# Moving two of four exps to the head of the next slot, and VectorE's low parts behind the first row minimum

## The edit

On ScalarE a slot began with the evictions and ended in: exp 0, exp 1, copy 2, exp 2, copy 3, exp 3. Now exps 2 and 3 of a quad are the first work of the next slot, ahead of the evictions, and the slot ends in: exp 0, copy 2, exp 1, copy 3. The high part of the context moves from the end of a slot to the next one, behind its evictions. On VectorE the low parts of the tile and of the context, which stood ahead of the masking, stand behind the first row minimum; in slot 14 that of the tile stays ahead. At the end of a chain the two last exps are taken first in the turn-over.

```diff
--- before.py
+++ after.py
@@ -1050,12 +1050,10 @@
             def attention_slot(u, s):
                 opens = u in OPENS
                 base = NG * body_of(u)
-                if s and tiles_in(u, s - 1)[0]:
-                    tile_low(tiles_in(u, s - 1)[0])
-                if s == 2 and not opens:
-                    context_low(base - 1)
-                if s in (10, 14):
-                    context_low(base + (s - 6) // TT)
+                amid, late = tiles_in(u, s - 1) if s else (None, None)
+                urgent = s == 14
+                if amid and urgent:
+                    tile_low(amid)
                 if not opens and OUT_AT < s <= OUT_AT + TT:
                     add_residual(("o", u - 1, s - OUT_AT - 1))
                 if KINDS[u // B] != "keys":
@@ -1063,8 +1061,14 @@
                 if s % TT == 0 and not (opens and s == 0):
                     invert(base + s // TT - 1)
                 row_minimum(u, s, 0)
-                if s and tiles_in(u, s - 1)[1]:
-                    tile_low(tiles_in(u, s - 1)[1])
+                if amid and not urgent:
+                    tile_low(amid)
+                if late:
+                    tile_low(late)
+                if s == 2 and not opens:
+                    context_low(base - 1)
+                if s in (10, 14):
+                    context_low(base + (s - 6) // TT)
                 if s % TT == 1 and not (opens and s == 1):
                     normalise(base + s // TT - 1)
                 if s == CTX_AT:
@@ -1236,11 +1240,15 @@
                 base = NG * body_of(u)
                 amid, late = tiles_in(u, s)
                 if not opening:
+                    exponent(G * quad - 2)
+                    exponent(G * quad - 1)
                     for key in jobs_in(u, s - 1) if s else jobs_in(u - 1, QUADS - 1):
                         if key[0] != "o":
                             evict(key)
                 if s == CTX_AT:
                     context_high(base)
+                if s % TT == 2 and s != 6 and not (u in OPENS and s == 2):
+                    context_high(base + s // TT - 1)
                 for piece in highs_in(u, s):
                     weight_high(piece)
                 if not opening:
@@ -1249,24 +1257,22 @@
                 if amid:
                     stage(amid)
                 exponent(G * quad)
+                if not opening:
+                    copy_item(G * (quad - 1) + 2)
                 exponent(G * quad + 1)
                 if not opening:
-                    copy_item(G * (quad - 1) + 2)
-                exponent(G * quad + 2)
-                if not opening:
                     copy_item(G * (quad - 1) + 3)
-                exponent(G * quad + 3)
                 if s % TT == 0 and not opening:
                     copy_reciprocals(base + s // TT - 1)
                 if late:
                     stage(late)
-                if s % TT == 1 and s != 5 and not (u in OPENS and s == 1):
-                    context_high(base + s // TT - 1)
 
             def turn_over(u):
                 end = QUADS * (body_of(u) + 1)
                 group = NG * (body_of(u) + 1) - 1
                 n = u + 1
+                exponent(G * end - 2)
+                exponent(G * end - 1)
                 for g in range(G):
                     copy_item(G * (end - 1) + g)
                     hidden(n, g)
```

## The computation

```python
def attention(q, k, v, mask):
    scores = jnp.einsum('bhqd,bhkd->bhqk', q, k) / jnp.sqrt(jnp.float32(HD))
    scores = scores * mask - 10000.0 * (1.0 - mask)
    probs = jax.nn.softmax(scores, axis=-1)
    return jnp.einsum('bhqk,bhkd->bhqd', probs, v)
...
ctx = merge_heads(attention(split_heads(q), split_heads(k), split_heads(v), ltor_mask))
attn_out = ctx @ w_ao + b_ao
x = hidden_states + attn_out
...
mlp_out = gelu(ln_out @ w1 + b1) @ w2 + b2
```

## Where the time went without the edit

| | |
|---|---|
| time, median of 3 runs | 2372.2 us (2370.07 to 2375.2) |
| time of the profiled execution | 2370.36 us |
| span of the profiled execution | 2368.6 us |
| TensorE busy, of the span | 2156.4 us, 91% |
| ScalarE busy | 1490.6 us, 63% |
| VectorE busy | 1295.2 us, 55% |
| GpSimd busy | 781.6 us, 33% |
| from 320 to 450 us (first chain), 130 us | TensorE 121.28, ScalarE 103.68, VectorE 102.01 us |
| from 1620 to 1750 us (second chain), 130 us | TensorE 124.59, ScalarE 105.91, VectorE 62.72 us |
| granted TensorE clock, mean of the span | 0.985 |

### One profiled run, no edit

The page is one execution under the profiler, slowest core; times in us unless marked ns, Lnnn a source line. Parts: engine busy times, 40 slices in busy tenths (PEclk is TensorE's granted clock), DMA queues, the critical chain, the costliest instruction groups (busy, mean ns, idle before and its releaser), DMA issues.

```text
span 2368.6 us, 44136 instructions
## 1 busy us (share of the span) xinstructions
PE 2156.4 (91%) x16897; PEld 1612.5 (68%) x16897; DVE 1295.2 (55%) x2433; ACT 1490.6 (63%) x3396; POOL 781.6 (33%) x729
## 2 busy tenths in 40 slices
PE   5899999989899999879987999999999979998899
PEld 3566666666666666658776887667676747777787
DVE  4777787887878787853332324454545453233231
ACT  4877778887877778862332325888878884233331
POOL 3312121171423223344454325140404154345430
PEclk9999999999999999989998999999999999999999
DMA  4001011021111111212123114010101031132211
GB/s 156 10 1 55 1 35 48 22 70 49 64 41 46 41 46 46 80 42 89 54 72 111 58 70 168 6 51 19 56 19 56 27 96 45 64 106 89 72 58 49
DMA packets 73719, 135.55 MB, mean 57 GB/s; under 512 B 8252, under 2 KB 8872, under 8 KB 73512
## 3 DMA queue, kind: packets, MB, share of 16 engines
q1 hardware_dynamic: 71784, 129.59, 16.5%
q10 hardware_dynamic: 1728, 3.15, 0.4%
HBM read 103.34 MB, written 29.36 MB: 56 GB/s over the span
## 4 chain that ended last, share of the span: by engine, by line
PE 59%; ACT 17%; DVE 8%; POOL 7%; issue 7%; DMA 1%; SPq 0%; ACTq 0%; POOLq 0%; DVEq 0%
PE psum L731 13%; PE psum L732 12%; PE psum L733 12%; PE psum L834 9%; ACT probs L1189 8%; PE psum L872 5%; PE psum L857 5%; ACT pT L1183 4%; DVE probs L998 3%; POOL xin L592 3%; ACT xin L1158 3%; DVE probs L1020 2%; PE psum L826 2%; POOL res L614 1%; PE psum L842 1%
## 5 line engine op out<-in xcount | busy, mean ns | idle before, releaser
L1183 ACT ACTIVATE pT<-psum 128x512 f32<-128x512 f32 x768 | 453.4, 593 | 215.8 <-PE psum L834 214.7
L1189 ACT ACTIVATE probs<-probs,rowmin 128x512 f32<-128x512 f32 x768 | 549.4, 718 | 45.4 <-DVE rowmin L1020 44.4
L834 PE MATMUL psum<-ident,probs 128*128 128x128 f32 x3072 | 471.6, 277 | 31.3 <-ACT xin L1158 29.4
L834 PEld LDWEIGHTS psum<-ident,probs 128*128 128x128 f32 x3072 | 361.3, 141 | 147.9 <-issue 87.2
L998 DVE SCALAR_TENSOR_TENSOR probs<-psum,mask 128x2048 f32<-128x2048 f32 x128 | 293.1, 2290 | 133.1 <-PE psum L857 133.1
L1020 DVE CUSTOM_DVE_ANT_0 probs<-probs,maskadd 128x512 f32<-128x512 f32 x512 | 359.4, 750 | 3.3
L1224 ACT ACTIVATE probs<-psum,vecs 128x512 f32<-128x512 f32 x128 | 88.3, 690 | 413.9 <-PE psum L733 413.8
L872 PEld LDWEIGHTS psum<-pT,v_sb 128*32 128x32 f32 x6144 | 158.9, 110 | 204.8 <-ACT pT L1183 146.0
L606 POOL COPY rspread<-rinv 128x512 f32<-128x512 f32 x48 | 40.1, 835 | 672.5 <-DVE rinv L1029 672.5
L872 PE MATMUL psum<-pT,v_sb 128*32 128x128 f32 x6144 | 210.4, 278 | 54.4 <-ACT pT L1183 54.3
L1047 DVE TENSOR_TENSOR hT_lo<-probs,hT_hi 128x512 fp32r<-128x512 f32 x128 | 94.5, 739 | 279.8 <-ACT hT_hi L1231 279.4
(11 more groups left out here) (78 smaller groups left out, 3747.9 us busy)
## 6 DMA issues: line engine op xcount, KB each, us to landing
resid<-res SPq DMA_DIRECT2D x96, 256.0 KB, 2.0
xin<-resid SPq DMA_DIRECT2D x96, 256.0 KB, 3.3
res<-resid SPq DMA_DIRECT2D x96, 256.0 KB, 4.7
xin<-in_ctx SPq DMA_DIRECT2D x32, 256.0 KB, 4.4
w_raw<-in_L_xattn_w SPq DMA_DIRECT2D x32, 256.0 KB, 3.9
xin<-in_x SPq DMA_DIRECT2D x16, 256.0 KB, 4.2
res<-in_x SPq DMA_DIRECT2D x16, 256.0 KB, 4.4
mask<-in_mask_Bx1xSxS_ff SPq DMA_DIRECT2D x16, 256.0 KB, 2.6
```

The costliest lines, as they stand in the source:

```text
L834: end = nc.tensor.transpose(dst[:, kt * P:(kt + 1) * P], probs[:, n % PROBS, kt * P:(kt + 1) * P], ident[:, :])
L1183: nc.scalar.activation(pT[:, n % G, :, :].rearrange("p k q -> p (k q)"), psum[:, TRANS + e % 2, :], ACT.Copy)\
L1189: nc.scalar.activation(probs[:, n % PROBS, :], probs[:, n % PROBS, :], ACT.Exp, bias=rowmin[:, c:c + 1], scale=-1.0, accum_out=rowsum[:, c ...
```

## On the chip

New time over old: 0.9737, so faster.

| | before | after |
|---|---|---|
| time, median | 2371.39 us | 2309.03 us (2308.44 to 2312.19, 4 runs) |
| ratio after to before, 95% interval | | 0.9737 [0.972, 0.9754] |
| span of the profiled execution | 2368.6 us | 2310.4 us |
| TensorE busy | 2156.4 us | 2157.8 us |
| TensorE idle (span less busy) | 212.2 us | 152.6 us |

The change takes 62 us off; 35 were forecast. TensorE does the same work in nearly the same time: what is gone is idle time of TensorE, 59.6 us of it in the profiled executions. Of the 6.9 us between the chains 3.3 are busy time of TensorE (404.6 and 401.3 us, at a granted clock of 0.96 and 0.98 there), so not all of them can be put down to the change.

The account below looks back on a forecast made before the run. TensorE was taken to bound the attention slots, waiting for ScalarE's late copies. Savings of 33 us and 8 us, less 6 us taken back, gave 35 us off: 2337 us, with 2318 to 2361 us in 8 of 10 cases.

Parts of the forecast that it names:

- TensorE bounds the slots, and the wait for the last copy is what can be had: Attention slots: TensorE is busy for most of each; its largest wait, values product for last copy, is 54.3 us.
- Taking an exp from ahead of the copies: ScalarE's slot: with one exp less ahead of them, copies three and four both come 0.70 us earlier.
- 33 us from the values product: Values product's 66 waits for the last copy, 0.82 us each: short ones vanish, long ones shrink, say 0.5 us each.
- 8 from the reciprocals: Turn of the reciprocals, waiting 11.3 us in 20 waits for copy three: about 8 us less.
- 6 taken back: Loss of 6 us: layer-norm slots wait for the tile instead; evictions come behind two exps in each chain's first unit.
- VectorE's low parts no longer delay the first exp: VectorE's low parts in the slot: they stop delaying ScalarE's first exp; no size was given.
- The other side: exps at the head hold up the evictions behind them: Slot head: 1.40 us of exps cost 0.3 us in some 130 projection slots, 39 us, giving 2386 us; slower: 0.10.
- Head of the next slot: Moved exps run during TensorE's scores and values; ScalarE still idles 1.15 us before the next slot's first copy.

## Review

### Why the kernel became faster by more than was forecast

The main cause: TensorE waited in the attention slots for ScalarE's last copies of turned probabilities, and those stood behind exps. With ScalarE's order of exps and copies alone changed (one exp less ahead of each of the last two copies) the kernel took 2330.81 us, 40 of the 62 us. The other 22 us come from the two parts of the context: VectorE no longer computes the low part ahead of masking the scores, and ScalarE computes the high part behind the evictions instead of at the end of a slot. With both and the exps changed and the tile's low part left in its old place the time was 2310.69 us, as good as the whole change's 2309.03; with the exps and the tile's low part changed and the context's two parts left as they were it was 2329.46.

Point by point:

- **TensorE bounds the slots, and the wait for the last copy is what can be had.** Right. TensorE's busy time stayed (2156.4 and 2157.8 us), its idle time fell by 59.6 us, and its waits for those copies, by the values product, the turn of the reciprocals and the turn of a tile, fell from 80.2 to 14.4 us.
- **Taking an exp from ahead of the copies: 33 us from the values product, 8 from the reciprocals, 6 taken back, 35 in all.** The mechanism was right, and 35 is close to the 40 us that this part measured, but that is partly luck: both sides of the sum were too small. With the exps alone moved the waits for the copies fell by 66 us (80.2 to 14.2), not by 41, and the waits for the evictions of q, k and v rose by 20 us (6.8 to 26.7), where 6 us were taken back for everything. The 66 waits of 54.3 us were priced at 0.5 us each and fell by 44 us; the turn of a tile, which waited 14.6 us for a copy, was left out and fell by 11.
- **VectorE's low parts no longer delay the first exp.** This was said, and then it had no term in the sum. This is the step that failed: the sum holds the moved exps alone and puts the rest of the change at nothing, without a reason. The context's high part, which the change moves on ScalarE, is not in the forecast at all. Measured, the low parts alone took 24 us off (2346.68 us), and on top of the exps the rest is 22 us (2330.81 to 2309.03).
- **What the low part did before.** VectorE stood idle 88.7 us, 36 times, before the context's low part, up to 4.0 us, and the masking stood behind it. In one such slot masking began 2.55 us after the scores had ended, ScalarE idled 1.09 us for the first row minimum, its copies came later, and TensorE waited 0.93 us for them in the next slot. By the shares of busy time VectorE, at 55%, looked harmless, but the order made it wait for ScalarE, and then ScalarE for it. With the low parts alone moved three slots of a unit of self attention, each right behind such a one, fell from 7.8 to 6.8 us. With the exps alone moved the same three slots fell by the same 1.0 us: there the two parts of the change remove one wait.
- **What the context's parts do once the exps are moved.** This is another mechanism, and it is on ScalarE. The high part, at the end of a slot, stood ahead of the two moved exps and of the eviction behind them, in three slots of a unit. In one of these TensorE waited 0.83 us for the eviction of q; with the high part behind the eviction it waits 0.22 us, and the slot is 0.61 us shorter, the time that the high part had held ScalarE. ScalarE was never idle in that stretch, so the late masking was not the reason. These three slots, over all units, make 14.3 of the 21.3 us that lie between the profiled executions with the exps alone and with the whole change; 5.8 us more lie between the two chains and were not followed. That the high part and not the low part makes the 14.3 us is read from the traces: no run moved one of them without the other on top of the exps.
- **Which low part.** Moving the tile's low part too is worth nothing that was measured (2310.69 us without it, 2309.03 with it). It costs VectorE 0.7 to 1.8 us ahead of the masking, but VectorE had that time free: with the exps alone moved it ended at 354.49 us in such a slot, and the scores, which masking waits for, at 355.62.
- **The other side: exps at the head hold up the evictions behind them.** The mechanism is real, but it does not outweigh. In the changed kernel the waits for the evictions of q, k and v are 16.0 us, 6.8 before; they were 26.7 with the exps alone moved. Those of q and k alone fell from 16.8 to 5.3 once the high part no longer stood ahead of the moved exps.
- **"Head of the next slot".** The place is not what helps. With the two exps closing their own slot the kernel took 2310.71 us, the same within the noise. The moved exps run during TensorE's scores and values in either form, as forecast.

What was not split: with the exps alone the context's high part also came earlier, because two exps fewer stood ahead of it at the end of the slot (VectorE's idle time before the low part fell to 41.1 us). How much of the 40 us is due to that was not measured by itself; slots that gained 1.0 us, where an exp is 0.70, suggest that some is.

The Trainium skill ("Perfetto Trace Analysis", Optimization Strategies) advises to optimise the engines that block the critical path when TensorE sits idle waiting for them. The trace agrees: moving instructions on ScalarE and VectorE, with no fewer of them, took 59.6 us of TensorE's idle time.

### What to carry to other kernels

In an in-order engine's program, put what the bound engine waits for ahead of what nobody needs soon; an exp, a copy or a high or low part that is needed a slot later can stand behind it. When a diff moves several things, give each its own term in the sum, also one that looks like bookkeeping: here the context's parts, under 0.8 us each, made a third of the gain. Look at an instruction ahead of critical work with the idle time before it, not with its duration alone: here 0.75 us of work stood behind a wait of 3.02 us. That idle time is no price yet (88.7 us of it were worth 24 us when the low parts alone were moved), only a sign of where to read one slot across all engines. And two parts of a change that remove the same wait must not both be paid for it.

### What the runs showed of the hardware

The schedule repeats closely: most slots of like units differ by some 0.02 us within a trace (slot 2 of units 1 and 2 before: 7.53 and 7.51 us), and most slots that an edit does not touch keep their length between kernels to the same 0.02 us, while the executions of one kernel spread over 0.2 to 0.4%. Slot lengths therefore tell edits apart that the total time cannot.

A copy on ScalarE is shown as 0.59 us, but the next instruction starts 0.48 us after the copy's start (303.87 to 304.35), so durations in the rows overlap. The Trainium skill ("Perfetto Trace Analysis", Optimizing Scalar/DVE Operations) says that the write acknowledgement overlaps with the next instruction. The trace shows such an overlap, 0.11 us here, but not what fills it. A chain on one engine is thus to be added up from starts.
